# Score rounds of the last turn in four PSUM banks instead of two

**Profiler page.** How to read it: one execution, slowest core, us unless ns; L and a number is a source line. 1 busy time by engine, 2 the same in 40 slices (tenths; PEclk the granted TensorE clock), 3 DMA queues, 4 the chain that set the end, 5 groups by cost and what they waited for, 6 DMA issues and landing times. The chain is left out here.

```text
span 415.2 us, 5814 instructions; the slowest of 8 cores (410.2 to 415.2 us)
## 1 busy us (share of the span) xinstructions
PE 360.6 (87%) x2060; PEld 172.8 (42%) x2060; DVE 257.0 (62%) x477; ACT 221.1 (53%) x477; POOL 147.0 (35%) x149
## 2 busy tenths in 40 slices
PE   3987798999999997889995999959977897979885
PEld 2653232343342323434442465723455632346641
DVE  0389777786566333768862799647657326757532
ACT  2461144463564764678973465323787342596254
POOL 4028343463200000058972181115755002854210
PEclk9999899999999999999999889778989988987999
DMA  6635980000000001970000000000120000120000
GB/s 181 163 105 154 326 229 2 1 2 0 2 0 2 1 2 30 298 283 2 0 2 2 0 0 0 2 0 2 34 57 2 2 0 0 25 66 2 2 0 25
DMA packets 8125, 20.81 MB, mean 50 GB/s; under 512 B 1392, under 2 KB 4976, under 8 KB 7316
## 3 DMA queue, kind: packets, MB, share of 16 engines
q1 hardware_dynamic: 8096, 20.44, 17.1%
HBM read 16.37 MB, written 2.88 MB: 46 GB/s over the span
## 5 line engine op out<-in xcount | busy, mean ns | idle before, releaser
L749 ACT ACTIVATE probs<-psum 128x512 f32<-128x512 f32 x64 | 37.8, 597 | 42.6 <-PE psum L576 36.8
L839 DVE TENSOR_REDUCE max_wide<-psum 128x1 f32<-128x512 f32 x64 | 41.0, 685 | 15.0 <-PE psum L559 14.6
L990 POOL TENSOR_TENSOR hidden_parts<-hidden_gated,hidden_parts 128x512 f16<-128x512 f32 x28 | 34.3, 1246 | 24.0 <-ACT hidden_parts L1062 24.0
L1997 ACT ACTIVATE l_probs<-psum,l_negmax,l_rq 128x128 f32<-128x128 f32 x64 | 28.5, 457 | 9.3 <-DVE l_negmax L2074 5.8
L467 POOL TENSOR_TENSOR rot<-turned_halves 128x512 f32<-128x512 f32 x16 | 20.4, 1292 | 35.8 <-DVE turned_halves L831 35.8
L1140 DVE TENSOR_TENSOR hidden_gated<-hidden,psum 128x512 f32<-128x512 f32 x32 | 21.2, 682 | 8.0 <-PE psum L1009 3.9
L1730 POOL TENSOR_TENSOR l_probs<-l_probs,l_prob_inverse 128x256 f32<-128x256 f32 x32 | 19.1, 613 | 19.5 <-DVE l_prob_inverse L2079 19.5
L574 PE MATMUL psum<-rot_hi,angle_hi 128*128 128x512 f16 x64 | 24.6, 385 | 0.8 <-ACT probs L749 0.7
L473 POOL TENSOR_TENSOR rot_lo<-rot,rot_hi 128x512 f16<-128x512 f32 x16 | 18.3, 1151 | 19.4 <-ACT rot_hi L742 19.4
L576 PE MATMUL psum<-rot_hi,angle_lo 128*128 128x512 f16 x64 | 24.3, 379 | 0.0
L575 PE MATMUL psum<-rot_lo,angle_hi 128*128 128x512 f16 x64 | 24.3, 379 | 0.0
(11 more groups left out here) (331 smaller groups left out, 870.7 us busy)
## 6 DMA issues: line engine op xcount, KB each, us to landing
l_weights<-in_l_weights SPq DMA_DIRECT2D x2, 2075.5 KB, 18.8
keys<-in_keys SPq DMA_DIRECT2D x1, 2048.0 KB, 11.2
values<-in_values SPq DMA_DIRECT2D x1, 2048.0 KB, 18.8
values<-values SPq DMA_DIRECT2D x14, 128.0 KB, 2.3
l_consts<-in_l_consts SPq DMA_DIRECT2D x1, 1104.0 KB, 9.3
ss_weights<-in_ss_weights SPq DMA_DIRECT2D x1, 812.0 KB
q_slots<-values SPq DMA_DIRECT2D x6, 128.0 KB, 2.2
k_slots<-values SPq DMA_DIRECT2D x6, 128.0 KB, 2.5
```

Of the source, the lines that this page charges most:

```text
L749: nc.scalar.activation(probs[(4 * t + j) % 3][:, 2 * pair + rr], score_ps[rr], ACT.Exp, scale=SCALE).then_inc(exped, 1)
L839: nc.vector.tensor_reduce(max_wide[:, k, pair, rr, 8:9], rough_banks(u, k)[rr], AX_X, ALU.max).then_inc(maxed, 1)
L990: nc.gpsimd.tensor_tensor(hg_parts[x % (BEHIND + 1)][:, 1], hg[x % BEHIND][:], hg_parts[x % (BEHIND + 1)][:, 0], ALU.subtract).then_inc(po ...
L1997: last = nc.scalar.activation(probs[u % 2][:, slot], score[u % 2][n][:, P * e:P * e + P], ACT.Exp, bias=negmax[u % 2][:, slot:slot + 1], s ...
```

**Timings so far.**

| what | before |
|---|---|
| time, median of 3 runs | 417.45 us (416.36 to 418.09) |
| profiled execution | 416.94 us |
| its span, slowest of 8 cores | 415.2 us (the others from 410.2 us) |
| mean granted clock of TensorE on that core | 0.951 |
| TensorE busy | 360.6 us, 87% |
| VectorE busy | 257.0 us, 62% |
| ScalarE busy | 221.1 us, 53% |
| GpSimd busy | 147.0 us, 35% |

**Reference program.**

```python
ac = jnp.einsum('bihd,bjhd->bhij', q, k)              # scores by content
bd_full = jnp.einsum('bihd,phd->bhip', q, p)          # scores by relative position
rel = jnp.arange(Ss)[:, None] - jnp.arange(Ss)[None, :] + (Ss - 1)
bd = bd_full[:, :, jnp.arange(Ss)[:, None], rel]
att = jax.nn.softmax((ac + bd) * scale, axis=-1)      # 16 heads of 8, 512 positions
attn_out = jnp.einsum('bhij,bjhd->bihd', att, v).reshape(Bs, Ss, Ds) @ wo
src = src + attn_out
x2 = _layernorm(src, ln2_g, ln2_b)
...                                                   # the experts
```

**Modification.** In the last turn the even rounds go on using banks 0 and 1, and the odd rounds use banks 6 and 7, which held the rough scores. The wait of TensorE ahead of a round changes with it: a round waits for the exponentials of two rounds before it (`at - 4`) instead of one (`at - 2`); the first round in banks 6 and 7 waits for the last maxima read out of them. The exponentials read the bank that the round used. The other turns are as they were.

```diff
--- before.py
+++ after.py
@@ -397,6 +397,10 @@
 
         def rough_banks(u, k):
             return score_ps if u == 0 and k % 2 else rough_ps
+
+        def score_banks(t, j, pair):
+
+            return rough_ps if t == TURNS - 1 and SCORE_STEPS.index((j, pair)) % 2 else score_ps
 
         def ends(t):
 
@@ -570,18 +574,24 @@
                     last.then_inc(max_turned, 1)
 
                 def by_position(t, j, pair, rr, start):
-                    keys, r, ps = slice(P * j, P * j + P), 2 * pair + rr, score_ps[rr]
+                    keys, r, ps = slice(P * j, P * j + P), 2 * pair + rr, score_banks(t, j, pair)[rr]
                     nc.tensor.matmul(ps, angle_hi[:, keys], rot_hi[t % 3][:, r], start=start, stop=False)
                     nc.tensor.matmul(ps, angle_hi[:, keys], rot_lo[t % 3][:, r], start=False, stop=False)
                     return nc.tensor.matmul(ps, angle_lo[:, keys], rot_hi[t % 3][:, r], start=False, stop=not start)
 
                 def by_content(t, j, pair, rr, start):
-                    return nc.tensor.matmul(score_ps[rr], ks[t][rows_of(rr), pair, P * j:P * j + P], qs[t][rows_of(rr), pair],
+                    return nc.tensor.matmul(score_banks(t, j, pair)[rr], ks[t][rows_of(rr), pair, P * j:P * j + P], qs[t][rows_of(rr), pair],
                                             start=start, stop=not start)
 
                 def wait_scores_free(t, j, pair, rr):
-                    if n_score(t, j, pair, rr) > 2:
-                        pe.wait_ge(exped, n_score(t, j, pair, rr) - 2)
+                    at, n = n_score(t, j, pair, rr), SCORE_STEPS.index((j, pair))
+                    if t < TURNS - 1 or n == 0:
+                        if at > 2:
+                            pe.wait_ge(exped, at - 2)
+                    elif n == 1:
+                        pe.wait_ge(maxed, n_rough(t, 1, NT - 1, rr))
+                    else:
+                        pe.wait_ge(exped, at - 4)
 
                 def scores_content(t, j, pair):
                     if t == 0:
@@ -746,7 +756,7 @@
                         act.wait_ge(weighed, 4 * t + j - 2)
                     for rr in range(2):
                         act.wait_ge(scored, n_score(t, j, pair, rr))
-                        nc.scalar.activation(probs[(4 * t + j) % 3][:, 2 * pair + rr], score_ps[rr], ACT.Exp, scale=SCALE).then_inc(exped, 1)
+                        nc.scalar.activation(probs[(4 * t + j) % 3][:, 2 * pair + rr], score_banks(t, j, pair)[rr], ACT.Exp, scale=SCALE).then_inc(exped, 1)
 
                 def copy_av(t):
                     act.wait_ge(weighed, 4 * t + 4)
```

**After the run.** The kernel now needs 0.7% less time.

The change makes the kernel faster: ratio 0.993, with an interval of 0.9913 to 0.9947, about 2.9 us; the medians of 22 runs each are 415.56 us with it and 418.12 us without (the ratios in this text are those of undisturbed executions of both kernels). The program has the same 5814 instructions. Its profiled execution took 414.72 us.

What follows compares the result with a forecast made beforehand. TensorE was taken to set the last turn's pace, losing 0.88 + 0.24 = 1.12 us to waits. With perhaps 0.1 us given back, 417.45 - 1.05 = 416.4 us was forecast, range 415.2 to 417.6 us.

Steps and rivals of the forecast that it cites:

- The two waits: Last turn, TensorE waiting for the previous round's exponentials: 0.88 us ahead of round 3 and 0.24 us ahead of round 7 go.
- What is given back: Last turn: little lost again; the weight split just ahead of the last exponentials may cost 0.1 us.
- The output product behind round 3: Last turn: needs av_normed, ending at 143.38 us; TensorE would arrive about 143.5 us, so little is given back.
- everything behind the turn moves forward as a whole: Stages after the last turn depend on its last exponentials and all start earlier, about 1.0 us less.
- The granted clock as the strongest way to another time: Later stages: one more 10.4 us slice at 0.7 rather than 0.9, 2 to 3 us more, about 419.6 us; over 0.5% slower: 0.05.
- The time itself: Whole kernel: 416.4 us predicted from 417.45 us, range 415.2 to 417.6 us; within 0.5%: 0.81.

**Why the prediction was right about the turn and wrong about the time.**

The main cause of the measured 2.9 us has two parts. The last turn of the attention (the last four heads) gives every core 0.92 us, since TensorE no longer waits for the exponentials of the round just before. The slowest core gains another 0.9 to 2 us in stages that were not changed, since it runs less of them at the lower of the two levels of TensorE's clock, 1.2 GHz instead of 2.4 GHz. Side by side on one chip, over 22 executions without and 11 with the change, the mean over the cores fell by 0.91 us and the slowest core by 1.77 us, at ratio 0.9955; the granted clock of the slowest core rose from 0.950 to 0.954, and the mean over all cores stayed at 0.960. The first comparison had 0.993.

- The two waits, expected at 0.88 us ahead of round 3 and 0.24 us ahead of round 7: right. Round 3 now starts 0.21 us behind the last product of round 2, where it took 1.10 us, and round 7 0.22 us behind round 6, where it took 0.46 us.
- What is given back, expected at about 0.1 us at the last exponentials: about 0.2 us was, and at another place. The last exponentials begin 19.07 us behind the first product of the turn, 20.00 us before, so next to nothing was lost there. The output product behind round 3, which the prediction had also looked at, did not wait. The products with the values behind round 4 did: they need the sum of the turn before, VectorE came to it only at 146.68 us after a piece of weight splitting, and they started 0.56 us behind the last product of the round, where it was 0.38 us before. The turn's gain was 0.92 us, where 1.05 us were forecast.
- That everything behind the turn moves forward as a whole, by about 1.0 us: this step failed. It holds for the mean core, not for the slowest, which sets the time. Behind the last sum of the turn the cores of one execution of the kernel before, with the same instructions, took from 249.78 us to 253.77 us. The four at 253.2 us and above had a mean granted clock of 0.919 to 0.928 on that way, the other four 0.934 to 0.946. The four are also those whose clock fell twice near the beginning of the state space stage (0.80 in the stretch from 225 to 230 us and 0.83 from 240 to 250 us on core 0). With the change no core of two profiled executions showed this pair, and the slowest took 251.9 us and 252.1 us.
- The granted clock as the strongest way to another time: the cause was named, with the wrong sign. One slice more at the lower clock was priced at 2 to 3 us (which from 416.4 us gives 418.4 to 419.4 us and not 419.6 us), and the clock brought the slowest core 0.9 to 2 us instead. The rows before the change already said that it weighed as much as the waits: cores of equal work had spans from 410.2 us to 415.2 us, at mean granted clocks from 0.950 to 0.967. The range would have had to hold it on both sides.
- The time itself: 415.56 us lies inside the range that was named, 415.2 to 417.6 us, by luck. The gain was 2.9 us where 1.05 us were forecast, and it was taken from 417.45 us, the median of 3 runs, where 22 runs gave 418.12 us.

What shows that it is the time at which the turn ends and not the banks: with four banks and products of 1.72 us put into the dense turn, so that it ended 0.81 us later than before, the pair of falls was back on two cores, and the kernel was slower than before the change, ratio 1.007 (1.0025 to 1.0114), where the products alone would have left 0.997 to 1.000. With 0.86 us put in, the pair was back on four cores and the ratio was 0.9984. Nor do the falls lie anywhere by chance: on all 16 cores of the two profiles with the change, one begins 94.6 to 96.3 us behind the last sum of the turn.

What stays open is how much of the time follows from it. With the old two banks and 2.58 us of products put in, the pair was gone as well, but the ratio was 1.0056 and not the 1.001 to 1.003 that two microseconds back would give; the slowest core had 1.0 us back. With 1.72 us put into the old two banks, one of the six cores that can be read had the pair, and three executions gave 1.0104, more than the products cost. So the pair is not the whole of it: other falls, further behind, take its place on some cores, and the slowest of eight is what they decide together. How large the gain is stays open too, 2.9 us or 1.9 us: the two comparisons differ by 1.0 us, less than the kernel before does between chips (medians of 416.46, 416.87 and 418.02 us on three of them), and the one of 1.9 us does not exclude that only the 0.92 us are real.

The Trainium skill, "TensorE: Matmul & The Clock Gate", section "Part 1: The HAM clock gate", states that the lower clock is the default state which activity releases, and that the monitor behind it runs freely and does not begin anew with a kernel. The trace agrees with the first as far as it goes: the fall near 228 us on core 0 comes after TensorE was busy for 3.08 of the 5 us from 220 us and stood idle from 224.55 us to 227.02 us; but core 1 stood idle for the same 2.47 us ahead of this stage, and its clock did not fall there. The second fits with cores of one execution that do the same work and meet the falls at different places; no run here shows it by itself.

**What to carry to other kernels.**

As far as this case goes: where a wait is taken out ahead of stages in which TensorE is busy with gaps, price the gain of the wait for the mean core, and give the slowest core's clock a term of its own, with both signs, as wide as the spread of the cores' spans before the change. Read the spans of all cores and their granted clocks first: here the spread between cores of equal work was 1%, and a gain of 0.2% on every core came out at 0.45% and at 0.7%. A microsecond that is won or lost early should be judged by the mean over the cores as well as by the time.

**What the hardware showed that was not expected.**

An idle stretch of 2.46 to 2.47 us at a stage boundary stands ahead of the state space stage on every core of one execution of the kernel before. On some cores the granted clock fell soon after it (near 228 us on core 0, 1 us after TensorE had begun again), on others it did not. The fall nearly doubled the products behind it, 1.91 us for a pair of 128x512 where 1.02 us are taken at full clock. Tenths of a microsecond seem to matter, as far as single executions tell: with a turn 0.25 us shorter than before four of eight cores had a pair of falls in the state space stage, with a turn 0.69 us shorter none. What a core took behind the turn follows its clock closely: over the 78 cores of ten profiles that can be read, the time from the last sum to the end and the mean granted clock on that way have a correlation of -0.92.
